# First attention: SyncE issues four weight loads between the two residual stores of a step, and the input tiles behind them

**Trace summary.** One profiled execution on the slowest core, in us unless ns is written; L12 is line 12 of the kernel. 1 busy time (PEld: TensorE's weight loads), 2 busy tenths in 40 slices (PEclk: granted clock), 3 DMA queues, 4 the chain that ended last, 5 costly groups with the idle time before them and its releaser, 6 DMA issues.

```text
span 2162.6 us, 31618 instructions; the slowest of 8 cores (2149.9 to 2162.6 us)
## 1 busy us (share of the span) xinstructions
PE 1694.6 (78%) x11076; PEld 965.2 (45%) x11076; DVE 1151.3 (53%) x2111; ACT 1024.6 (47%) x1370; POOL 371.5 (17%) x262
## 2 busy tenths in 40 slices
PE   2678465661799999999667676767764899999998
PEld 2455343440344444444445354535442444444444
DVE  3476565763566666665333333433242666666663
ACT  3577465671445455454244334433431455554453
POOL 1000255573211111111000000000011111111110
PEclk9698877886899999999887788878876999999999
DMA  9986355357711001100201101110013001111000
GB/s 180 273 250 216 97 176 167 107 195 184 118 40 40 29 31 40 40 30 21 90 1 40 59 30 40 50 59 21 30 49 118 20 20 40 40 40 40 22 29 30
DMA packets 58282, 167.55 MB, mean 77 GB/s; under 512 B 5888, under 2 KB 6144, under 8 KB 57872
## 3 DMA queue, kind: packets, MB, share of 16 engines
q1 hardware_dynamic: 49520, 148.22, 20.6%
q0 software_dynamic: 8608, 17.30, 5.1%
HBM read 149.25 MB, written 33.55 MB: 85 GB/s over the span
## 4 chain that ended last, share of the span: by engine, by line
PE 64%; DMA 10%; DVE 9%; ACT 7%; issue 6%; POOL 2%; SPq 2%; DVEq 0%; ACTq 0%; POOLq 0%
PE pb L585 20%; PE pb L572 20%; PE pb L641 6%; PE pb L661 3%; DMA w<-w_t 2%; DMA r_hbm<-xt 2%; PE pbf L670 2%; DMA ident<-c_ident 2%; DMA warena<-wv_t 2%; PE pbf L678 2%; PE pb L670 1%; PE pb L561 1%; PE pb L678 1%; PE pbf L561 1%; ACT qfT L983 1%
## 5 line engine op out<-in xcount | busy, mean ns | idle before, releaser
L572 PE MATMUL pb<-w,xqT 128*128 128x512 fp8e4 x2048 | 475.3, 384 | 6.6 <-ACT xqT L903 4.4
L585 PE MATMUL pb<-w,hqT 128*128 128x512 fp8e4 x2048 | 451.8, 379 | 0.0
L585 PEld LDWEIGHTS pb<-w,hqT 128*128 128x128 bf16 x2048 | 199.2, 98 | 234.5
L572 PEld LDWEIGHTS pb<-w,xqT 128*128 128x128 bf16 x2048 | 197.0, 99 | 225.9 <-issue 17.8
L1267 DVE SCALAR_TENSOR_TENSOR hbuf<-pb,fx,b1r 128x512 f32<-128x512 f32 x256 | 188.8, 747 | 160.2 <-PE pb L572 155.5
L915 ACT ACTIVATE hbuf<-hbuf 128x1024 f32<-128x1024 f32 x128 | 134.6, 1052 | 121.6 <-DVE hbuf L1267 117.3
L1274 DVE TENSOR_REDUCE fx<-hbuf 128x1 f32<-128x1024 f32 x128 | 155.0, 1211 | 4.4 <-ACT hbuf L915 0.5
L909 ACT ACTIVATE hqT<-pb,cst 128x1024 bf16<-128x1024 f16 x64 | 71.3, 1114 | 176.4 <-PE pb L561 176.4
L920 ACT ACTIVATE sqjunk<-hbuf 128x1024 bf16<-128x1024 f32 x128 | 135.0, 1054 | 9.3 <-ACT hbuf L915 0.4
L641 PE MATMUL pb<-xnT,warena 128*128 128x256 bf16 x1024 | 128.8, 294 | 1.6 <-ACT xnT L961 1.3
L400 POOL TENSOR_TENSOR fx<-fx,cst 128x1 f32<-128x1 f32 x32 | 30.2, 943 | 559.0 <-DVE fx L1240 510.1
(11 more groups left out here) (209 smaller groups left out, 2579.3 us busy)
## 6 DMA issues: line engine op xcount, KB each, us to landing
w<-w_t SPq DMA_DIRECT2D x32, 1024.0 KB, 16.4
xt<-r_hbm SPq DMA_DIRECT2D x64, 512.0 KB, 4.1
r_hbm<-xt SPq DMA_DIRECT2D x44, 512.0 KB, 3.0
w<-w_t SPq DMA_DIRECT2D x42, 512.0 KB, 6.2
y<-xt SPq DMA_DIRECT2D x16, 512.0 KB, 2.9
stage<-w_t SPq DMA_DIRECT2D x14, 512.0 KB, 4.7
xt<-x SPq DMA_DIRECT2D x12, 512.0 KB, 4.8
warena<-w_t SPq DMA_DIRECT2D x8, 512.0 KB, 6.0
```

The costliest lines, as they stand in the source:

```text
L572: m = e.matmul(pb[cb % 4][:], xqT[:, 128 * ic:128 * ic + 128], W8[:, 4096 * cb + 512 * ic:4096 * cb + 512 * ic + 512], start=(ic == 0), st ...
L585: m = e.matmul(pb[4 + oh][:], hqT[:, 128 * hc:128 * hc + 128], W8[:, o:o + 512], start=(hc == 0), stop=(hc == 31))
```

**Starting point.**

| what | value |
|---|---|
| time, median of 3 runs | 2164.51 us (2162.72 to 2176.31) |
| profiled execution, its own time | 2163.75 us |
| its span (slowest core) | 2162.6 us |
| span of the other cores | 2149.9 to 2162.0 us |
| busy share of the span: PE / DVE / ACT / POOL | 78% / 53% / 47% / 17% |
| end of the last VectorE work of the first attention | 507.9 us |
| DMA, 88 to 130 us | 295 GB/s, its engines busy 91% |
| DMA, 130 to 170 us | 238 GB/s, busy 78% |
| DMA, 280 to 320 us | 198 GB/s, busy 65% |
| ACT waiting for halves (L805 <- DMA w), 235 to 500 us | 53.7 us in 13 waits |
| DVE waiting for input tiles (L1071 <- DMA w), 235 to 500 us | 21.6 us in 2 waits |

**Reference program.**

```python
x = x + attn_a(_layernorm(x))     # first attention
x = x + ffn(_layernorm(x), w1, b1, w2, b2)
x = x + attn_b(_layernorm(x))     # second attention
x = x + ffn(_layernorm(x), w1, b1, w2, b2)

# attn_a
x_prev = shift x by one token
k, v = (x*mix_k + x_prev*(1-mix_k)) @ Wk.T, (x*mix_v + x_prev*(1-mix_v)) @ Wv.T
r = sigmoid((x*mix_r + x_prev*(1-mix_r)) @ Wr.T)
return r * _wkv(k, v, time_decay, time_first) @ Wo.T   # _wkv: a scan over the tokens

# in ffn, for w1 (1024 x 4096) and w2 (4096 x 1024)
scale = 1.0 / clip(mean(abs(w)), EPS)
wq = clip(round(w * scale), -1, 1) / scale
```

**Patch.** SyncE's order within a step is rearranged; no transfer is added or left out, and all waits for data stay. Before, a step issued 4 whole loads and 8 halves, then two pairs of (store of a tile, wait until it has landed, load of the next tile into its buffer), then the rest of the weights. Now it issues 4 whole loads and 4 halves, the first store, 4 halves, the second store, 4 whole loads and 4 halves, then the two input tiles (each behind the wait for its buffer's store), then the remaining halves.

```diff
--- before.py
+++ after.py
@@ -267,19 +267,24 @@
             halves = [i for i in range(64) if half_step(i) == gg]
             for i in range(8 * gg + 7, min(8 * gg + 11, 32)):
                 load_whole(e, i)
-            for i in halves[0:8]:
+            for i in halves[0:4]:
                 load_half(e, i)
-            if gg:
-                for t in (2 * gg - 2, 2 * gg - 1):
-                    k = t % 6
+            for t in (2 * gg - 2, 2 * gg - 1):
+                if gg:
                     e.wait_ge(S["v_res"], 2 * t + 2)
-                    e.dma_start(out=r1v[:, t, :], in_=xa(t)).then_inc(S["d_r%d" % k], 16)
-                    if t + 6 < NCH:
-                        e.wait_ge(S["d_r%d" % k], 16 * (t // 6 + 1))
-                        e.dma_start(out=xa(t), in_=xv_[:, t + 6, :]).then_inc(S["d_x%d" % k], 16)
+                    e.dma_start(out=r1v[:, t, :], in_=xa(t)).then_inc(S["d_r%d" % (t % 6)], 16)
+                if t % 2 == 0:
+                    for i in halves[4:8]:
+                        load_half(e, i)
             for i in range(8 * gg + 11, min(8 * gg + 15, 32)):
                 load_whole(e, i)
-            for i in halves[8:]:
+            for i in halves[8:12]:
+                load_half(e, i)
+            for t in (2 * gg + 4, 2 * gg + 5):
+                if gg and t < NCH:
+                    e.wait_ge(S["d_r%d" % (t % 6)], 16 * (t // 6))
+                    e.dma_start(out=xa(t), in_=xv_[:, t, :]).then_inc(S["d_x%d" % (t % 6)], 16)
+            for i in halves[12:]:
                 load_half(e, i)
 
     def ffn_stream(e, f, src, dst):
```

**Outcome.** About level: a run takes 0.44% more time than it did.

The changed kernel took 2173.7 us (median of 20 runs) where the kernel before took 2166.0 us: the ratio is 1.0044, with a 95% interval of 1.0022 to 1.0065, about 9.5 us slower by the ratio and 7.7 us by the two medians. The prediction had said 2161 us and a small gain.

The account below looks back on a forecast made before the run. Steps 1 to 3 were taken as bound by DMA near its limit (295 GB/s) with VectorE, steps 4 and 5 by SyncE's weight-buffer refills. Terms +8 +5 -4 -4 -8 = -3 us gave 2161 us, range 2148 to 2177.

Parts of the forecast that it names:

- steps 1 and 2: First attention: input tiles queue behind four 1 MB weight loads; 8 us lost in the first, about 5 us in the second.
- step 4: First attention: weights issued ahead of the tiles shorten ScalarE's 7.93 us wait; about 4 us back.
- Step 3: First attention: the two input tiles no longer wait for one another; 4 us off.
- Step 5: First attention: weights issued ahead of the tiles remove nearly all of ScalarE's 7.98 us wait; 8 us back.
- The 18 us wait for the first tile of step 3's pair: First attention: VectorE's 18.62 us wait stays in the main, since its stores still follow weights awaiting the last summing pass.
- The parts behind the first attention: Passes after the first attention (to 508 us): claimed untouched by the change.
- The strongest case on the other side: First attention: steps 1 and 2 cost 13 us in full, later waits only move to buffer freeing; near 2174 us.

**Why the prediction was wrong.**

- **Main cause of the measured slowdown: in steps 1 and 2 the two input tiles queue behind four weight loads of 1 MB.** With the new order in these two steps alone the kernel ran 20 us slower (ratio 1.0094); with the whole change, but the tiles issued ahead of those four loads in these two steps, it ran 12.5 us faster than before (ratio 0.9942). In the changed kernel the tiles are issued at 144.21 us and VectorE takes up the first at 157.26 us, after 12.49 us of waiting; 52 us later it waits 9.38 us for the next pair. In the kernel before it waited 2.32 us in step 1 and not at all in step 2. The scans of the same step stand behind that work in VectorE's program, and the normalised tile that TensorE transposes is made from it, so the wait goes through: with the new order in these two steps alone they took 18.5 us longer and the kernel 20 us.
- **It is the data already under way, more than the late issue.** In step 1 of the kernel before the second tile was issued at 143.67 us and landed in 5.08 us; in the changed kernel the pair is issued at 144.21 us, hardly later, and its first tile takes 12.97 us. With the tiles issued behind only three of the four loads, at 139.30 us, they still took 12.45 us to land, and the kernel gained only part of the loss back (2162.45 us against 2149.33 us with the tiles first). In both cases the DMA was 97% busy from issue to landing, at 308 and 300 GB/s. The late issue has a part as well: SyncE can issue the last of the four loads only when ScalarE's pass has freed its buffer (143.75 us), and the tiles stand behind it in its order; without that load ahead they were issued 4.9 us sooner and landed 5.4 us sooner. The two parts were not taken apart further. By the page "DMA: Bandwidth & Descriptors" of the Trainium skill, section "Queues, rings and completion order", each DMA engine takes the descriptors of one ring in order, though it doesn't promise that they complete in order. The traces agree with the first half: SyncE issued all of these transfers, and a 512 KB tile behind a load just issued took over 12 us where one with a little traffic ahead of it took 5.08 us in the kernel before.
- **The step that failed, first part: the gain in step 4.** The prediction read ScalarE's 7.93 us wait for weights there and took half of it off, 4 us. The wait did go, but the step took 2.3 us longer: 6.3 of the 10.6 us by which the sum was off. With the new order in step 4 alone the kernel stayed where it was (ratio 0.9991): the step took 1.5 us longer, the next 1.9 us less. The step ends by VectorE's chain, in which it waits for GpSimd's clips, 2.1 us each time, before it gets to the tiles' statistics. Those waits stand in the kernel before too, so a shorter wait of ScalarE beside them gives nothing. Of the 2.3 us about 0.7 us is one pair of VectorE operations (`SCALAR_TENSOR_TENSOR`) behind the last cast: 0.88 us on all eight cores before, with no clip of GpSimd beside it, and 1.63 or 1.64 us on all eight in the changed kernel, where it runs beside a clip. The rest is open; the first wait of the step for a weight is up to 3 us longer (11.21 us against 8.04 us on core 7), and no run took this apart.
- **Second part: the cost in steps 1 and 2.** The prediction added up the bytes between the landing of the first store and that of the second tile, at 295 GB/s, and got 8 us for step 1 and 5 us for step 2. They cost 9.3 and 8.8 us; of the 10.6 us 1.3 and 3.8 us come from here. The rate was not at fault (282 GB/s from 137.5 to 157.2 us, 292 GB/s from 187.2 to 209.6 us). On the slowest core of each kernel, the sum's time for the second tile was the time at which the first landed: 157.18 us where 157 had been said, and in step 2 209.56 us where 178 plus 20 us, shifted by the 10.3 us already lost, give 208.4 us. VectorE starts on the second tile 1.9 us after the first, so it came at 159.14 and 211.53 us. That explains the miss in step 2, 3.1 us on these cores, as 1.9 us for the order and 1.2 us for the arrival; why step 1 shows less of it in the medians of all cores (1.3 us) is open.
- **What was right.** Step 3 was put at -4 us and gave -2.8 us; its second tile comes 2.6 us behind the first, not 4.9 us, since the two no longer wait for one another. The new order in step 3 alone was not run. Step 5 was put at -8 us and gave -10.0 us; with the new order there alone it gave -7.3 us in the step and 8.4 us in the kernel. The 18 us wait for the first tile of step 3's pair stayed (18.62 us before, 18.30 us after), as said. The parts behind the first attention did not move: the end of the first attention came 7.8 us later, the median of the kernel 7.7 us.
- **The sum.** Predicted +8 +5 -4 -4 -8 = -3 us; measured +9.3 +8.8 -2.8 +2.3 -10.0 = +7.6 us. The strongest case on the other side (the first two steps lose their 13 us and the waits of the later ones only move) had been put at 2174 us, and the time was 2173.7 us. That the number fits is luck: 18 us were lost and 10.5 us came back. Its first half came true and more, its second half is true of step 4 but not of step 5. A loss of 18 us in two steps and a gain of 13 us in two others, with 2 us of loss in a fifth, make up a change of 0.44%.

**What to carry to other kernels.**

Where one queue carries a stream of bulk loads that nobody waits for yet and small transfers that the critical engine needs next, the small ones go first; moving the two 512 KB tiles ahead of 4 MB of weights, in two steps, was worth some 22 us here. A store-then-load pair that blocks the queue costs only where a transfer behind it is waited for (8.4 us in step 5, nothing in step 4), so change the order step by step and not with one rule for all. And price each step by its own last-ending wait: the 6 us missed in step 4 came from the wait of an engine that was not last there. Where an engine takes two tiles one after the other, ask when the first lands: of the 4 us missed in step 2 about 2 us came from counting to the second.

**What the runs showed of the hardware that was not expected.**

The time that a 512 KB tile takes from issue to landing depended more on what was under way than on when it was issued: 5.08 us with one store beside it, 12.45 us behind three and 12.97 us behind four 1 MB loads issued just ahead (slowest cores). That three and four differ so little was not expected from counting the loads, since 1 MB at 302 GB/s is 3.5 us. Counting what the DMA moved fits better: between issue and landing it was 97% busy in both cases and moved about 3.7 MB (12.45 us at 300 GB/s) and 4.0 MB (13.0 us at 308 GB/s). The tiles behind four were issued 4.9 us later, and what was ahead of them had that time to drain; this is an explanation, and no run tests it.

A pair of VectorE operations on 128x256 float32 took 0.88 us or 1.63 us. In step 4 it was 0.88 us on every core in the three kernels that keep the old order there (before, new order in steps 1 and 2 only, new order in step 5 only), and 1.63 or 1.64 us on every core in the five others. In the first three no GpSimd clip ran beside it, in the five others a clip ran through the whole of it. In other steps a pair beside a clip was often short as well, so a clip beside it is not the whole condition.
